# A graph network on one core: node-row lead of two, four gather buffers, joints inside the attention's stage

### What does this kernel compute?

```python
h = relu(layernorm(x))
# layer 0: attention over the edges that enter a node, 4 heads of 32
xt = (h @ W.T + bias).reshape(n, 4, 32)
alpha = leaky_relu(sum(xt * a_src)[src] + sum(xt * a_dst)[dst], 0.2)
ex = exp(alpha - segment_max(alpha, dst)[dst])
x = x + segment_sum(xt[src] * ex / (segment_sum(ex, dst)[dst] + 1e-16), dst)
# layer 1: masked mean over the edges that leave a node
h = relu(layernorm(x))
hid = relu(h[src] @ W1[:128] + h[dst] @ W1[128:] + b1)
mask = sigmoid(hid @ W2 + b2)
agg = segment_sum(mask * h[dst], src) / (segment_sum(mask, src) + 1e-9)
x = x + relu(where(deg > 0, 0.5 * h + 0.5 * agg, h) @ Wl + bl)
```

### Which lines change?

- nodes_in: LAG goes from 5 to 2. The marks of the edges are made two slots earlier. The keys of the joints, their transposes and all that depends on the edges alone (the `Joint.keys` and `Joint.matches` methods, formerly in joints) are computed at the end of this stage. The first chunk's target rows (by_dst) are loaded there as well.
- attention: four buffers of gathered source rows in place of two, and GpSimd gathers three chunks ahead of its scatters in place of one. The scaled rows (`mixed`) lie in PSUM, in the tile of the fades, and not in SBUF. The zeros that clear `sums` are written by ScalarE and not by VectorE.
- joints: the block is gone. What depends on the attention's sums follows the last chunk in the attention's block; the two gathers of x rows go ahead of the last 14 scatters.

```diff
-LAG = NB
+LAG = 2
...
+def quad_chunks(eng, body):
+    def at(c, k, h):
+        return c, h % 2, 2 * k + h // 2, h, k
+
+    for c in range(SRC_BUFS):
+        body(*at(c, 0, c))
+    with eng.Fori(1, ECHUNKS // SRC_BUFS) as k:
+        for h in range(SRC_BUFS):
+            body(*at(SRC_BUFS * k + h, k, h))
...
 # nodes_in, SyncE, behind its chunks
+            for h in range(-(-EC // NC)):
+                wait_apart(sp, k.sp_past, e_stored[h], 16)
+            sp.dma_start(first.dst[0][:, :, :], by_dst[:, 0:EC, :]).then_inc(first.streamed[0], 16)
...
 # nodes_in, VectorE
-    MARKS_AT = NCHUNKS + 2
+    MARKS_AT = NCHUNKS
...
+                joint.keys(v, k, e, link)
+                v.sem_inc(keyed, 1)
...
             lagged_chunks(v, body, lead=2)
+            matches()
...
 # attention
-    mixed = m.sb("mixed_rows", [P, EC, D])
+    mixed = fades_ps[:, 0:EC * D].rearrange("p (j f) -> p j f", j=EC)
...
 # attention, GpSimd
-            with pool.Fori(0, ECHUNKS // 2 - 1) as t:
-                pick(2 * t + 1, 1)
-                put_rows(2 * t, 0)
-                pick(2 * t + 2, 0)
-                put_rows(2 * t + 1, 1)
-            pick(ECHUNKS - 1, 1)
-            put_rows(ECHUNKS - 2, 0)
-            put_rows(ECHUNKS - 1, 1)
+            LEAD = SRC_BUFS - 1
+            for c in range(1, LEAD):
+                pick(c, c)
+            with pool.Fori(0, ECHUNKS // SRC_BUFS - 1) as t:
+                for h in range(SRC_BUFS):
+                    put_rows(SRC_BUFS * t + h, h % 2)
+                    pick(SRC_BUFS * t + (h + LEAD), (h + LEAD) % SRC_BUFS)
+            for c in range(ECHUNKS - SRC_BUFS, ECHUNKS):
+                if c == ECHUNKS - 1:
+                    gather_joint_rows()
+                put_rows(c, c % 2)
+                if c + LEAD < ECHUNKS:
+                    pick(c + LEAD, (c + LEAD) % SRC_BUFS)
+            wait_apart(pool, k.pool_past, j_ready, 1)
+            for i in range(2):
+                pool.indirect_dma_start(pairs[:, :], bass.IndirectOffsetOnAxis(joint.put[i][:, 0:1], 0), j_rows[i][:, :], None,
+                                        bounds_check=N - 1, oob_is_err=False).then_inc(j_out, 16)
+            for b in range(2):
+                wait_apart(pool, k.pool_past, h_out[b], 16 * (ECHUNKS // 2))
+            pool.indirect_dma_start(h_rev.rearrange("p t f -> (p t) f"), bass.IndirectOffsetOnAxis(joint.h_put[:, 0:1], 0),
+                                    j_h[1][:, :], None, bounds_check=P * T - 1, oob_is_err=False).then_inc(j_out, 16)
             for b in range(2):
                 wait_apart(pool, k.pool_past, put[b], PUTS * (ECHUNKS // 2))
+            wait_apart(pool, k.pool_past, j_out, 48)
...
 # attention, VectorE, in a chunk
-                first.indices(v, e, c + 2, b)
+                first.indices(v, e, c + SRC_BUFS, b4)
...
 # attention, ScalarE, first
+            act.activation(zeros[:, :], k.ones[:, 0:1].to_broadcast([P, EC * AGG]), ACT.Copy, scale=0.0).then_inc(cleared, 1)
...
 # program
             run(nodes_in, e, first, joint, x, by_src, by_dst, pairs, spent)
-            run(attention, e, first, by_src, by_dst, pairs, h_rev, sums, joint)
-        run(joints, e, x, pairs, h_rev, joint)
+            run(attention, e, first, x, by_src, by_dst, pairs, h_rev, sums, joint)
```

More of the change, by code:

```diff
@@ L41 @@
 SLOTS = EC + 1
+SRC_BUFS = 4
 PAD_DST = P * T - 1
@@ L54 @@
 NGROUPS = -(-NC // NGROUP)
-assert ECHUNKS % 2 == 0 and NGROUPS == 4
+assert SRC_BUFS == 4 and ECHUNKS % SRC_BUFS == 0 and NGROUPS == 4
 assert 0 < T - NCHUNKS * NC <= NGROUP
@@ L254, in __init__ @@
     def __init__(self, m):
-        self.rows = [m.sb(f"at_src{i}", [P, EC, XT]) for i in range(2)]
-        self.at = [m.sb(f"src_at{i}", [P, EC], I32) for i in range(2)]
+        self.rows = [m.sb("at_src0", [P, EC, XT])]
+        self.at = [m.sb(f"src_at{i}", [P, EC], I32) for i in range(SRC_BUFS)]
+        self.dst = [m.sb("at_dst0", [P, EC, XD])]
         self.ready = m.sem("at_indices")
-        self.picked = m.sems("at_picked", 2)
+        self.picked = m.sems("at_picked", SRC_BUFS)
+        self.streamed = m.sems("at_streamed", 2)
     def indices(self, v, e, c, b):
@@ L267, in pick, with __init__, keys, matches @@
                                     bass.IndirectOffsetOnAxis(self.at[b][:, j:j + 1], 0)).then_inc(self.picked[b], 16)
+class Joint:
+    W = D + HEADS
+    def __init__(self, m):
+        self.head = m.sb("head_state", [P, D + 2 * HEADS])
+        self.tail = m.sb("tail_state", [P, D + 2 * HEADS])
+        self.head_len = m.sb("head_len", [P, 1])
+        self.key = m.sb("j_key", [P, 2])
+        self.key_at = [m.sb(f"j_at{i}", [P, 1], I32) for i in range(2)]
+        self.same = [m.sb(f"j_same{i}", [P, 2, P]) for i in range(2)]
+        self.pen = [m.sb(f"j_pen{i}", [P, 2, P]) for i in range(2)]
+        self.put = [m.sb(f"j_put{i}", [P, 1], I32) for i in range(2)]
+        self.h_put = m.sb("j_h_put", [P, 1], I32)
+        self.flat = m.sb("j_flat", [P, 4])
+        self.cnt = m.sb("j_cnt", [P, 2])
+        self.far = m.sb("j_far", [P, 2])
+        self.scrap = m.sb("j_scrap", [P, P])
+        self.edge0 = m.sb("j_edge0", [P, 1])
+    def keys(self, v, k, e, link):
+        key, flat = self.key, self.flat
+        first, last = e.dst_f[:, 0:1], e.dst_f[:, T - 1:T]
+        v.tensor_copy(key[:, 0:1], last)
+        v.tensor_copy(self.key_at[0][:, :], e.dst_pick[:, T - 1:T])
+        v.tensor_copy(self.key_at[1][:, :], e.dst_pick[:, 0:1])
+        link(v.tensor_tensor(flat[:, 0:1], first, last, op=ALU.is_equal))
+        v.tensor_tensor(flat[:, 1:2], flat[:, 0:1], k.trash[:, :], op=ALU.mult)
+        link(v.tensor_scalar(flat[:, 2:3], flat[:, 0:1], -1.0, 1.0, op0=ALU.mult, op1=ALU.add))
+        link(v.tensor_tensor(flat[:, 3:4], flat[:, 2:3], first, op=ALU.mult))
+        link(v.scalar_tensor_tensor(out=key[:, 1:2], in0=flat[:, 1:2], scalar=-1.0, in1=flat[:, 3:4],
+                                    op0=ALU.mult, op1=ALU.add))
+    def matches(self, v, k, key_rows, link):
+        key, flat, cnt, far, edge0 = self.key, self.flat, self.cnt, self.far, self.edge0
+        for i in range(2):
+            link(v.tensor_scalar(self.same[i][:, :, :], key_rows, key[:, i:i + 1], None, op0=ALU.is_equal))
+        for i in range(2):
+            v.tensor_scalar(self.pen[i][:, :, :], self.same[i][:, :, :], -1.0, BIG, op0=ALU.add, op1=ALU.mult)
+        v.tensor_reduce(cnt[:, 1:2], self.same[1][:, 0, :], AX.X, ALU.max)
+        link(v.tensor_tensor(self.scrap[:, :], self.same[0][:, 0, :], k.upto[:, :], op=ALU.mult))
+        v.tensor_scalar(edge0[:, :], k.trash[:, :], float(1 - N), float(T), op0=ALU.add, op1=ALU.mult)
+        link(v.tensor_reduce(cnt[:, 0:1], self.scrap[:, :], AX.X, ALU.add))
+        v.tensor_scalar(flat[:, 3:4], cnt[:, 1:2], -1.0, 1.0, op0=ALU.mult, op1=ALU.add)
+        v.tensor_tensor(edge0[:, :], edge0[:, :], self.head_len[:, :], op=ALU.subtract)
+        link(v.tensor_scalar(flat[:, 0:1], cnt[:, 0:1], 1.0, None, op0=ALU.is_equal))
+        link(v.tensor_tensor(flat[:, 1:2], flat[:, 3:4], flat[:, 2:3], op=ALU.mult))
+        for i in range(2):
+            ins = v.scalar_tensor_tensor(out=far[:, i:i + 1], in0=key[:, i:i + 1], scalar=-float(SKIP), in1=flat[:, i:i + 1],
+                                         op0=ALU.add, op1=ALU.mult)
+        link(v.scalar_tensor_tensor(out=edge0[:, :], in0=edge0[:, :], scalar=-float(SKIP), in1=flat[:, 2:3],
+                                    op0=ALU.add, op1=ALU.mult))
+        for i in range(2):
+            v.tensor_scalar(self.put[i][:, :], far[:, i:i + 1], float(SKIP), None, op0=ALU.add)
+        link(v.tensor_scalar(self.h_put[:, :], edge0[:, :], float(SKIP), None, op0=ALU.add))
@@ L679, in marks @@
                 v.tensor_scalar(e.go_on_rev[:, ::-1], e.last[:, :], -1.0, 1.0, op0=ALU.mult, op1=ALU.add)
-                v.tensor_reduce(joint["head_len"][:, :], in_head[:, :], AX.X, ALU.add)
+                v.tensor_reduce(joint.head_len[:, :], in_head[:, :], AX.X, ALU.add)
                 link(v.tensor_scalar(work[:, :], in_tail[:, :], -1.0, 1.0, op0=ALU.mult, op1=ALU.add))
@@ L693, in marks, with matches, link @@
                 link(v.tensor_scalar(e.pick_rev[:, 0:T][:, ::-1], src_f[:, :], 2.0, 1.0, op0=ALU.mult, op1=ALU.add))
+                joint.keys(v, k, e, link)
+                v.sem_inc(keyed, 1)
+            def matches():
+                done = [0]
+                def link(ins):
+                    done[0] += 1
+                    ins.then_inc(matched, 1)
+                    v.wait_ge(matched, done[0])
+                v.wait_ge(key_turned, 1)
+                joint.matches(v, k, ps_t[1][:, 0:2 * P].rearrange("p (a f) -> p a f", a=2), link)
             def indices(c, buf):
@@ L758, in keep, with keep_scores @@
                                 k.b1[0:p, :].unsqueeze(1).to_broadcast([p, n, D]), op=ALU.add).then_inc(mul_kept, 1)
-            def keep_scores(ch):
+            def keep_scores(slot):
```

(169 more changed lines are left out.)

170 lines of the change are left out of this document (20 added, 150 removed).

### Where does the old version spend its time?

The page is one execution under the profiler, slowest core; times in us unless marked ns, Lnnn a source line. Parts: engine busy times, 40 slices in busy tenths (PEclk is TensorE's granted clock), DMA queues, the critical chain, the costliest instruction groups (busy, mean ns, idle before and its releaser), DMA issues. The chain is left out here.

```text
span 3218.3 us, 36026 instructions
## 1 busy us (share of the span) xinstructions
PE 1293.9 (40%) x8254; PEld 1177.8 (37%) x8254; DVE 1988.2 (62%) x5921; ACT 1193.5 (37%) x2707; POOL 2193.8 (68%) x1973
## 2 busy tenths in 40 slices
PE   5778876121122111222125334433343333430776
PEld 5778776111112111121125233332333233320555
DVE  7667765677776777767656444544454444530999
ACT  5677775333333333333212122111211122111887
POOL 6577777577777777777647888888888888874000
PEclk9888886555555655555556566656666566655999
DMA  7889885344334443344323333333334444433996
GB/s 224 301 308 315 316 310 193 120 143 137 127 127 139 137 142 126 127 137 132 104 68 55 61 63 61 63 60 62 62 61 72 78 82 78 82 37 92 283 325 203
DMA packets 332452, 451.59 MB, mean 140 GB/s; under 512 B 43206, under 2 KB 272128, under 8 KB 327390
## 3 DMA queue, kind: packets, MB, share of 16 engines
q1 hardware_dynamic: 216542, 312.63, 28.4%
q0 software_dynamic: 113088, 137.57, 21.8%
q10 hardware_dynamic: 2752, 0.60, 0.1%
HBM read 209.19 MB, written 261.01 MB: 146 GB/s over the span
## 5 line engine op out<-in xcount | busy, mean ns | idle before, releaser
L1464 POOL DMA_INDIRECT sums<-me_out,me_to x392 | 634.2, 1618 | 152.6 <-issue 114.9
L984 POOL DMA_INDIRECT node_pairs<-at_out,put_at x392 | 413.4, 1055 | 153.6 <-issue 118.5
L622 POOL DMA_INDIRECT dst_rows<-in_x_dram,in_dst_at x392 | 375.1, 957 | 163.7 <-issue 113.4
L1457 POOL DMA_INDIRECT me_prod<-node_pairs,me_at x392 | 389.5, 994 | 128.0 <-issue 118.9
L266 POOL DMA_INDIRECT at_src<-by_src,src_at x392 | 375.6, 958 | 127.4 <-issue 119.8
L1176 PE MATMUL at_ps_t<-ident,at_h 128*128 128x128 f32 x392 | 101.4, 402 | 821.1 <-ACT at_h L1157 728.7
L1176 PEld LDWEIGHTS at_ps_t<-ident,at_h 128*128 128x128 f32 x392 | 71.5, 211 | 837.1 <-ACT at_h L1157 836.7
L1668 PE MATMUL me_ps_q<-w_dst,me_turned 128*128 128x128 f32 x784 | 142.1, 345 | 381.6 <-DVE me_prod L1587 381.6
L1529 DVE SCALAR_TENSOR_TENSOR me_same<-me_ps_r,me_keys,upto 128x128 f32<-128x128 f32 x392 | 115.2, 347 | 269.7 <-PE me_ps_r L1646 269.6
L1668 PEld LDWEIGHTS me_ps_q<-w_dst,me_turned 128*128 128x128 f32 x784 | 130.7, 255 | 391.8 <-issue 388.4
L1679 PE MATMUL me_ps_v<-me_msg,me_same 128*128 128x130 f32 x784 | 172.3, 351 | 201.4 <-DVE me_msg L1600 201.4
(11 more groups left out here) (259 smaller groups left out, 4653.5 us busy)
## 6 DMA issues: line engine op xcount, KB each, us to landing
node_pairs<-pair_rows SPq DMA_DIRECT2D x39, 1300.0 KB
at_dst<-by_dst SPq DMA_DIRECT2D x28, 924.0 KB, 6.6
by_src<-src_rows SPq DMA_DIRECT2D x39, 660.0 KB
by_dst<-dst_rows SPq DMA_DIRECT2D x39, 660.0 KB
sums<-zeros SPq DMA_DIRECT2D x28, 910.0 KB, 4.3
no_total<-sums SPq DMA_DIRECT2D x39, 650.0 KB, 7.1
h_rev<-at_h SPq DMA_DIRECT2D x28, 896.0 KB, 3.9
me_h<-h_rev SPq DMA_DIRECT2D x196, 128.0 KB, 2.1
```

What stands on the lines that cost most here:

```text
L622: pool.indirect_dma_start(dst_rows[coming.buf][:, j, 0:D], None, x[:, :], bass.IndirectOffsetOnAxis(dst_at[coming.buf][:, j:j + 1], 0)).th ...
L984: pool.indirect_dma_start(pairs[:, :], bass.IndirectOffsetOnAxis(put_at[b][:, j:j + 1], 0), out_rows[b][:, j, :], None, bounds_check=N - 1 ...
L1457: pool.indirect_dma_start(prod[b][:, j, :], None, halves[:, :], bass.IndirectOffsetOnAxis(at_in[b][:, j:j + 1], 0)).then_inc(picked[b], 16)
L1464: pool.indirect_dma_start(sums[:, :], bass.IndirectOffsetOnAxis(at_out[b][:, i:i + 1], 0), out[b][:, i, :], None, compute_op=ALU.add).then ...
```

### How long did it take before?

| what | before |
|---|---|
| median of 3 runs | 3219.78 us (3216.21 to 3222.34) |
| profiled execution, its time / its span | 3220.1 us / 3218.3 us |
| busy share PE, PEld, DVE, ACT, POOL | 40%, 37%, 62%, 37%, 68% |
| nodes_in, gathers of x rows (392), POOL | 375.1 us busy, 163.7 us idle before them, 113.4 us of that issue |
| first work of the attention (VectorE) | at 566.88 us of the span |
| first gather of the messages (POOL) | at 1651.26 us of the span |

### Did it help?

Change in run time: -2.6%.

The changed kernel took 3132.44 us (median of 4 runs, 3132.05 to 3145.07); the kernel before took 3219.04 us beside it. The ratio is 0.9739, with a 95% interval from 0.9721 to 0.9757: 87 us less. The forecast was 3137 us, 83 us less than the 3219.78 us that it started from.

The account below looks back on a forecast made before the run. GpSimd's gathers and scatters were taken to bound the attention. Attention 35 us, joints 28 us and first stage 20 us sum to 83 us less, giving 3137 us, between 3112 and 3163 us.

Parts of the forecast that it names:

- wait for the first chunk's rows: Start of the attention: chunk 2's gathers and early target rows fill GpSimd's idle 21.48 us, counted as 21 us gained.
- wait for the last chunk's rows: End of the attention: chunk 27 is finished while chunk 26 is scattered, so GpSimd's idle 13.30 us gives 13 us.
- small waits in between: Attention, between its two ends: some 4 us of small waits go too.
- two gathers for the joints, now in the attention: Attention: two gathers for the joints add 2.5 us.
- scatters themselves, steady part: Attention's steady part: scatters taken at 1.36 us each, with no gain counted for them.
- joints behind the last scatter: Last scatter to first gather of the messages: 40.4 us shrink to an estimated 12 us, 28 us less.
- first stage: First stage: GpSimd's 26.57 us wait for a free buffer hardly remains; only 20 us counted, as stores keep DMA queues busy.
- GpSimd bounds the attention: Attention: GpSimd's 14 scatters and 14 gathers make 36.8 us a chunk, while VectorE waits 2.8 us a chunk.
- the longer gather lead pays at its two ends: Attention: the deeper lead gains 21 us at the start and 13 us at the end.
- the deeper lead gains nothing in the steady part: Attention between its ends: GpSimd is the bound there, so gathering further ahead gains nothing.
- strongest way to end slower: Attention: scaled rows in PSUM cost VectorE 6 us more a chunk, losing 90 us, about 3227 us; slower 0.05.
- the joints' chain on VectorE runs while GpSimd issues the last scatters: Attention's end: the chain overlaps the last 14 scatters; three scatters, landing and block end stay, 12 us; 28 us less.

### Why was the prediction right in its time, and wrong in four of its terms?

The main cause of the gain is the order and length of GpSimd's indirect DMAs in the attention: from its first gather to its last scatter the stage fell from 1044.2 to 986.3 us, 57.9 of the 88.1 us between the two profiles. Of that, 34.2 us are waits at the two ends that the longer lead and the earlier first rows removed, and 25.5 us are scatters that VectorE no longer holds up. Putting the joints inside the attention's stage gave 23.1 us and the first stage 8.2 us. That the forecast of 3137 us came so near to the 3132.44 us measured is luck in part: a gain of 25.5 us that it missed made up for three that it set too high, by 20.4 us together.

| term of the sum | predicted | measured |
|---|---|---|
| wait for the first chunk's rows (21.48 us before) | 21 us | 21.2 us |
| wait for the last chunk's rows (13.30 us before) | 13 us | 13.0 us |
| small waits in between | 4 us | 0.3 us |
| two gathers for the joints, now in the attention | -2.5 us | -2.6 us |
| scatters themselves, steady part | 0 | 25.5 us |
| joints behind the last scatter | 28 us | 23.1 us |
| first stage | 20 us | 8.2 us |

- That GpSimd bounds the attention, and that the longer gather lead pays at its two ends: right, and shown. With the lead put back to one chunk, and all else as changed, the kernel took 3164.0 us; its attention was 23.0 us longer, and GpSimd's waits for the first and the last chunk's rows (12.88 and 10.66 us) make that up. The other 8.6 us at the start come from VectorE, which finishes the first rows sooner: most of it with chunk 0's target rows, which now lie ready when the attention's block begins and for which it stood 5.58 us before. No run takes these 8.6 us apart.
- That some 4 us of small waits between the chunks go too: a misreading. The waits put down to VectorE there are 0.30 us each, which is the gap that stands between any two of these instructions. The gap stays when VectorE is no longer what ends it; the gathers' idle time, without the two waits ahead of the attention, went only from 119.1 to 118.8 us.
- That the deeper lead gains nothing in the steady part, between the ends, is true. But the sum took this for the whole change, and of the scaled rows in PSUM it feared only a cost (6 us a chunk in the strongest way to end slower). This step failed: a term put at nothing was a gain of 25.5 us. In PSUM the rows are written in 2.03 us in place of 3.18 us, and the addition that reads them takes 2.02 us either way. But VectorE wasn't the bound: it stood 2.8 us a chunk for gathered rows. The gain is that GpSimd is no longer held up. Before, one scatter in nearly every chunk started inside that addition, whose two inputs lay in SBUF, and in the steady part took 1.69 to 2.02 us in place of 0.98 us. With the scaled rows alone moved to PSUM the kernel before went from 3218.2 to 3191.3 us. With them alone moved back to SBUF the changed kernel took 3178.1 us, 46 us more, of which 37.7 us are longer gathers and scatters. With another operation of the chunk given its second input from SBUF, the changed kernel took 3170.5 us, and a gather beside that operation 2.31 us in place of 0.95 us. The Trainium skill, SBUF — State Buffer, section "Who interferes with whom", states: "A DVE instruction with two SBUF inputs contends with a GpSimd instruction that reads SBUF". The trace agrees: the 83 held instructions of three kernels, which take their row indices from SBUF, end 0.81 to 0.90 us after the VectorE operation. The same section tells of a probe in which a tensor_tensor did not stall a DMA; here one with two SBUF inputs holds up the issue of an indirect DMA, by 1.0 us in the scatter of 1.95 us, and the measurement decides.
- That the joints' chain on VectorE runs while GpSimd issues the last scatters: the mechanism was right, the size 5 us too large. VectorE finished the chain 1.80 us after the last scatter. But of the 12 us that the sum left for the joints' three scatters, their landing and the block's end, the block's end alone took 10.96 us, and the whole stretch 16.3 us. Before, such a wait, of 10.40 us, stood between the attention's last scatters and the joints, and only 2.87 us behind the joints' own three. The sum counted most of the 10.40 us as the joints' and so as gained; it stayed.
- That the first stage gains 20 us: the wait of 26.57 us for a buffer went, as forecast, but gave back 8.2 us by the two profiles, and 2.4 us by the means of four profiles with this stage and two with the old one. The gathers of x rows ended some 32 us earlier (509.5 in place of 541.8 us), and then GpSimd stood 24.69 us for stores of node rows. With the lag of five slots back the kernel took 3140.7 us, 8 us more, with overlapping intervals. With the marks of the edges made two slots later, behind the last node chunks' results on VectorE, the time stayed where it was, 3137.8 us. Taken by stretches of 100 us from 80 to 480 us, DMA moved 302 to 318 GB/s before, at 85 to 90% busy, and 312 to 318 GB/s after, at 90 to 92%: there was little more for it to move in the time that the wait gave back. That DMA bounds this stage is argued from these rows and not shown. What bounds its last 50 us is open, as equal code spread by 11 us there from profile to profile.

### What carries over to other kernels?

Where GpSimd's issue of indirect DMAs is the bound, look for instructions of unusual length in its timeline, and at what VectorE runs at that moment: one input moved to PSUM took 27 us off a kernel without a single instruction fewer. When a wait disappears, ask what the engine will stand for next before counting it in full, and count only waits above the ordinary gap between instructions. A forecast can land on the time with wrong terms of opposite sign, so check the terms against the stages.

### What did the runs show of the hardware?

- An indirect DMA that GpSimd starts inside a VectorE tensor_tensor of 128 x 1792 float32 with both inputs in SBUF is held up until that operation ends, and itself ends 0.81 to 0.90 us behind it. Gathers took up to 2.74 us in place of 0.95 us, scatters up to 2.78 us in place of 0.98 us; the VectorE operation took 2.02 to 2.08 us, against 2.02 to 2.03 us with one input in PSUM. How much it costs depends on where the start falls: 25.5 us over 28 chunks in the order of before, 37.7 us in the new order.
- A VectorE multiplication of 128 x 1792 float32 whose result is written with a stride of 512 bytes took 3.18 us into SBUF and 2.03 us into PSUM.
- At the end of the attention's block, 10.96 us passed between GpSimd's last scatter and the next block's first gather. DMA moved nothing from 1552 to 1560 us; what is waited for there isn't shown.
